# Diagonal scores of a permuted attention formed apart, and where the shared expert's down products go: a six-stage decoder block in fp32 on one core

## The chip, the cores and the metric

One core of a Trainium2 chip runs the whole kernel. The metric is the device time of one execution in microseconds (us). Engines are named as in the profile: PE is TensorE's matrix products, PEld its weight loads, DVE is VectorE, ACT is ScalarE, POOL is GpSimd and SP is SyncE, which here only issues transfers.

## The reference, cut to what matters

The kernel computes two decoder layers for a batch of 4 sequences of 512 tokens and width 128: A (attention, 16 heads), B (attention of small heads to a 77-token context), C (8 GELU experts), D (attention of which only the diagonal weights are used), E (attention to 589 keys) and F (8 SwiGLU experts with one chosen per token, and one shared expert). The change is in D and at the border of D and F:

```python
scale = 1.0 / np.sqrt(hid)                       # hid = 128
Q = (X_embed @ W_q + b_q) * scale ; K = (X_embed @ W_k + b_k) * scale
Q, K, V = (t.reshape(n, heads, l, d) for ...)    # 4, 16, 512, 8: a plain reshape
scores = jnp.einsum('neax,nebx->neab', Q, K)
A = jax.nn.softmax(scores, axis=2)               # over a
diag = jnp.diagonal(A, axis1=2, axis2=3)
out = (diag[..., None] * V).reshape(n, l, hid) @ W_o + b_o
# F, the shared expert, added after the chosen one:
ys = jax.nn.silu(x_ @ w_gate_s.T) * (x_ @ w_up_s.T) @ w_down_s.T
```

A "head" of D is thus 32 tokens by 16 groups of 8 columns. The weight of one key is exp(its own score minus the maximum) over the sum of exp(score minus the maximum).

## The kernel before, in words

Everything for one sequence is held in SBUF, and the four sequences (b = 0 to 3) are worked through one after another, each through A, B, C, D, E. F of sequence b-1 runs beside C and D of sequence b, so D of b = 0 has no expert work beside it, and F of the last sequence runs alone at the end. Each engine has a stream of instructions in a fixed order written out by hand, and semaphores tie the streams together. All products are recorded on line L540 (a helper).

Stage D of one sequence: q, k and v are projected (`qd`, `kd`, `vT`: 128 columns of the model by 512 tokens), q and k are split in a high and a low part, written to DRAM and read back permuted. Then comes a loop over 64 score tiles (`TILES`), four for each of 16 heads e: n = 4e + i. Every 16 tiles make a quarter u (128 tokens), for which q and k are read back anew. For each tile

- PE forms 128 keys by 512 queries in PSUM bank n % 5, and waits for the exponentials of tile n-5 before that;
- DVE takes the negated maximum of a row (`negm`, L1547);
- ACT takes the exponential with that bias and adds up the row (`sums`, L1156); the 512 exponentials go to `ex`;
- after the four tiles of a head, POOL multiplies their first 128 columns by the identity (L510) and folds the halves (L513), and DVE adds up the 64 that are left (`diagonal_sum`, L1514), two heads behind, which gives `diag`. Every fourth head DVE takes 1/sum (L1517), and POOL multiplies `diag` by it (L518) and lays the weights out by tokens (`weights_spread`, L520) in `rr`.

After the loop PE spreads the weights over the 8 columns of a group with four products for each quarter (`spread`, 128x128), DVE multiplies by `vT` (L1573), PE multiplies by `woD`, and DVE adds the residual (L1608). The products are fp32 where the operands are `spread`, `ovT`, gate, up and down, and each such product has two records in the trace; the scores are fp32r, with one record each.

For b > 0 the experts' work stands between the tiles. `SLOTS_F` names 15 tiles (0, 4, 8, 12, 17, 21, 25, 29, 34, 38, 42, 46, 51, 55, 59); at such a tile n PE does a gate product (bank 5) after the score, at n+1 an up product (bank 6), and at every second one, at n+2, the 8 down products (bank 7). ACT does the tanh, DVE `gated` (L1486) after the maximum of tile n+2, `hidden` (L1496) after n+3 and `add_expert` (L1452) after n+4 at every second slot. After the loop come the shared expert's down products in bank 7, which wait for the add of the expert before, its add (L1455) and `experts_stats`, the statistics of F's layer norm (L1198, L1205).

At the start of the kernel a block named setup loads and splits weights. SP issues `plain_loads` in it, and the next block starts for all engines when each has left this one.

Of the kernel before, what the change touches and what calls it, by code (L numbers as in the profile page):

```python
# [9 lines left out]
ALU = mybir.AluOpType  # L10
# [43 lines left out]
    "fold_D": HEADS, "resid_D": 1, "zero_D": 1, "qkv_D": 3, "qk32_D": 2, "hi_D": 2, "lo_D": 2, "scratch0_D": 64, "scratch1_D": 64,  # L54
    "qk0_D": 48, "qk1_D": 48, "qk2_D": 48, "qk3_D": 48, "score_D": TILES, "negmax_D": TILES, "prob_D": TILES, "mask_D": HEADS,
    "dsum_D": HEADS, "rec_D": 4, "w_D": 3, "v_D": 1, "r_D": 3, "r_last_D": 1, "spread_D": 2, "ov_D": 2, "proj_D": 1,
# [6 lines left out]
def build(nc, a):  # L63
    with ExitStack() as ctx:
# [21 lines left out]
        ident, tok_eye, spread = sb("ident", [P, P]), sb("tok_eye", [P, TH]), sb("spread", [P, 4, P])  # L86
        head_mask, expert_no = sb("head_mask", [P, HEADS]), sb("expert_no", [P, EXP])
# [19 lines left out]
        negm, sums, rec, diag = (sb(n, [P, TILES]) for n in ("negm", "sums", "rec", "diag"))  # L107
# [51 lines left out]
        ex0, ex1, dg0, dg1, qd, kd, vT, ovT, rr, xd, *rest = parts(arena, 4 * 640, 4 * 640, *[4 * P] * 2, *[T] * 4, 4 * T, *[T] * 5, 2 * T, 2 * T, T, T)  # L159
# [3 lines left out]
        ex, dg, rr = [ex0, ex1], [v.rearrange("p (i q) -> p i q", i=4) for v in (dg0, dg1)], rr.rearrange("p (i t) -> p i t", i=4)  # L163
# [9 lines left out]
        def weights_spread(u):  # L173

            shape = [P, 4, 4, TH]
            out = rr[:, :, P * u:P * u + P].rearrange("p i (e t) -> p i e t", e=4)
            w = diag[:, 16 * u:16 * u + 16].rearrange("p (e i) -> p i e", i=4)
            return out, w[:, :, :, None].to_broadcast(shape), tok_eye[:][:, None, None, :].to_broadcast(shape)
# [22 lines left out]
        D_ = sigs("D", "fold resid zero qkv qk32 hi lo scratch0 scratch1 qk0 qk1 qk2 qk3 score negmax prob mask dsum rec w v r r_last spread ov proj")  # L201
# [9 lines left out]
        plain_loads = [(t[:], a[n]) for n, t in plain_w.items() if n not in small] + [(spread[:], a["spread"]), (att_wo[:], a["woA"])]  # L211
# [9 lines left out]
        EARLY = 2 * EXP + 2 - len(SLOTS_F)  # L221
        batch = [0]
# [205 lines left out]
        def _(pool):  # L428
# [30 lines left out]
            for b in range(BATCH):  # L459
# [45 lines left out]
                for e in range(HEADS):  # L505
                    pool.wait_ge(D_["prob"], past(D_["prob"]) + 4 * e + 4)
                    if e >= 2:
                        pool.wait_ge(D_["dsum"], past(D_["dsum"]) + e - 1)
                    v = ex[e % 2].rearrange("p (i k) -> p i k", k=640)[:, :, 0:P]
                    nc.gpsimd.tensor_tensor(dg[e % 2], v, ident[:, None, :].to_broadcast([P, 4, P]), ALU.mult).then_inc(D_["mask"], 1)  # L510
                    pool.wait_ge(D_["mask"], past(D_["mask"]) + e + 1)
                    half = dg[e % 2][:, :, 0:P // 2]
                    nc.gpsimd.tensor_tensor(half, half, dg[e % 2][:, :, P // 2:P], ALU.add).then_inc(D_["fold"], 1)  # L513
                    if e % 4 == 1 and e > 1:
                        u = (e - 5) // 4
                        c = slice(16 * u, 16 * u + 16)
                        pool.wait_ge(D_["rec"], past(D_["rec"]) + u + 1)
                        nc.gpsimd.tensor_tensor(diag[:, c], diag[:, c], rec[:, c], ALU.mult).then_inc(D_["w"], 1)  # L518
                        pool.wait_ge(D_["w"], past(D_["w"]) + u + 1)
                        nc.gpsimd.tensor_tensor(*weights_spread(u), ALU.mult).then_inc(D_["r"], 1)  # L520
                if b:
                    expert_inverse_roots()
                inverse_roots(b, 4, veps5, rstd5)
                inverse_roots(b, 5)
# [7 lines left out]
        def _(pe):  # L532
# [372 lines left out]

            def gate_beside(j):
                pe.wait_ge(F_["gated"], past(F_["gated"]) + j)
                gate(j, 5)
# [5 lines left out]
            def down_beside(d):  # L914
                pe.wait_ge(F_["acc"], past(F_["acc"]) + d)
                down(d, 7)

            def diagonal_attention(b, experts):
# [18 lines left out]
                for n in range(TILES):  # L937
# [4 lines left out]
                    if n >= 5:  # L942
                        pe.wait_ge(s["prob"], past(s["prob"]) + n - 4)
                    mm(ps[:, n % 5, :], ks[u % 2][:, e % 4, 4 * i:4 * i + 4, :].rearrange("p c t -> p (c t)"),
                       qs[u % 2][:, :, TH * (e % 4):TH * (e % 4) + TH]).then_inc(s["score"], 1)
                    if experts and n in SLOTS_F:
                        gate_beside(EARLY + SLOTS_F.index(n))
# [6 lines left out]
                if experts:  # L954
                    down_beside(EXP)
                pe.wait_ge(s["prob"], past(s["prob"]) + TILES - 4)
                pe.wait_ge(s["r"], past(s["r"]) + 3)
                for u in range(TT):
                    if u == TT - 1:
                        pe.wait_ge(s["r_last"], past(s["r_last"]) + 1)  # L960
                    for i in range(4):
# [212 lines left out]
        def _(dve):  # L1174
# [416 lines left out]
            for b in range(BATCH):  # L1591
# [23 lines left out]
                if b:  # L1615
                    experts_norm()
# [67 lines left out]
```

## Time and profile before

| | us |
|---|---|
| median of 3 runs | 1846.21 (1844.91 to 1847.32) |
| the profiled execution, its own time | 1846.8 |
| its span in the trace | 1844.4 |
| PE busy (records) | 1629.1, 88% |
| DVE busy | 1359.1, 74% |
| ACT busy | 808.5, 44% |
| POOL busy | 848.2, 46% |
| mean granted clock of TensorE | 0.951 |

The table is read as shares of one whole; the stages have different limits, so the stretches of stage D are looked at one by one. The loop of D runs from 239 to 283 us for b = 0 and from 649 to 727, 1090 to 1169 and 1539 to 1617 us for b = 1 to 3.

### The profile page before, as it was taken

The numbers are of one execution on the slowest core, as the hardware profiler recorded it, in microseconds if no ns is written. First come the engines' busy times: TensorE is split into PE (matmuls) and PEld (weight loads), VectorE is DVE, ScalarE is ACT, GpSimd is POOL, SyncE is SP. The second block draws the span as 40 slices with busy tenths as digits, with TensorE's granted clock in tenths as the row PEclk, the third lists the DMA queues.
The fourth block names the chain that finished last, engine by engine and source line by source line (L and its number), as shares of the span: only waits on it lengthen the run. The fifth ranks groups of instructions, "written<-read, shape, count | busy, mean of one in ns | idle before, by whom it ended". The sixth has DMA issues, their size and how long they took to land.

```text
span 1844.4 us, 23998 instructions
## 1 busy us (share of the span) xinstructions
PE 1629.1 (88%) x9104; PEld 966.6 (52%) x9104; DVE 1359.1 (74%) x2211; ACT 808.5 (44%) x1363; POOL 848.2 (46%) x543
## 2 busy tenths in 40 slices
PE   3998888999997877899998878899999887779988
PEld 2446636455446645544545654645554574464455
DVE  4796686786886678688696679768779567967844
ACT  3442373444542365344443437344445244724421
POOL 2564362664663334266466224346645432516640
PEclk9999957999999999899999989889999998989999
DMA  9000220001000220001000220000100022000000
GB/s 352 1 1 1 84 66 14 1 35 47 1 1 11 92 45 4 19 1 69 12 1 1 80 46 23 19 1 1 69 12 1 1 81 58 12 6 1 1 1 6
DMA packets 30554, 58.90 MB, mean 32 GB/s; under 512 B 19234, under 2 KB 24106, under 8 KB 27881
## 3 DMA queue, kind: packets, MB, share of 16 engines
q1 hardware_dynamic: 29848, 56.61, 9.1%
q8 instruction: 72, 1.18, 0.3%
q0 software_dynamic: 592, 0.77, 0.2%
q14 instruction: 42, 0.34, 0.1%
HBM read 45.84 MB, written 11.53 MB: 31 GB/s over the span
## 4 chain that ended last, share of the span: by engine, by line
PE 66%; DVE 20%; ACT 5%; issue 3%; DMA 1%; POOL 1%; SPq 1%; DVEq 0%; ACTq 0%
PE ps L540 63%; ACT arena L1156 2%; DVE negm L1547 2%; DVE over_sum L1326 2%; DVE minus_max L1318 2%; DVE arena L1331 1%; PE ps L654 1%; PE ps L843 1%; DVE x L1452 1%; DVE arena L1496 1%; DVE arena L1420 1%; ACT arena L1070 1%; DMA arena_r<-k_scratch 1%; DVE arena L1486 1%; DVE negm L1417 1%
## 5 line engine op out<-in xcount | busy, mean ns | idle before, releaser
L457 POOL TENSOR_TENSOR arena<-arena 128x1024 f32<-128x1024 f32 x224 | 545.1, 2433 | 503.1 <-ACT arena L1070 485.6
L540 PE MATMUL ps<-arena_r 64*128 64x512 f32 (+3 forms) x2744 | 551.0, 434 | 33.3 <-DMA arena_r<-k_scratch 23.9
L1070 ACT ACTIVATE arena<-ps 128x1024 f32<-128x1024 f32 (+1 forms) x288 | 294.8, 1023 | 366.6 <-PE ps L540 366.6
L540 PEld LDWEIGHTS ps<-arena_r 64*128 64x128 f32 (+2 forms) x2744 | 260.5, 188 | 325.1 <-issue 137.7
L1318 DVE TENSOR_REDUCE minus_max<-ps 128x2 f32<-128x1024 f32 x224 | 269.6, 1203 | 120.1 <-PE ps L540 119.9
L540 PE MATMUL ps<-arena 128*64 128x512 f32 (+1 forms) x1152 | 298.3, 615 | 0.0
L1326 DVE RECIPROCAL over_sum<-ps 128x256 f32<-128x256 f32 x128 | 221.9, 1742 | 88.4 <-PE ps L540 88.0
L1156 ACT ACTIVATE arena<-ps,negm 128x512 f32<-128x512 f32 x256 | 174.2, 703 | 93.3 <-DVE negm L1547 93.2
L1547 DVE TENSOR_REDUCE negm<-ps 128x1 f32<-128x512 f32 x256 | 165.9, 679 | 45.4 <-PE ps L540 45.4
L510 POOL TENSOR_TENSOR arena<-arena,ident 128x512 f32<-128x512 f32 x64 | 81.5, 1273 | 200.5 <-ACT arena L1156 145.9
L540 PEld LDWEIGHTS ps<-arena 128*64 128x64 f32 (+1 forms) x1152 | 65.6, 136 | 119.9 <-issue 118.7
L540 PE MATMUL ps<-keyh,att_w 128*128 128x512 f32 (+1 forms) x312 | 117.0, 429 | 9.7 <-DVE keyl L1256 9.7
L540 PE MATMUL ps<-arena_r,lift 64*128 64x512 f32 (+1 forms) x576 | 119.9, 412 | 0.0
L540 PE MATMUL ps<-key,gateF 128*128 128x512 f32 x144 | 81.7, 651 | 37.5 <-DVE arena L1486 36.6
L1331 DVE TENSOR_TENSOR arena<-arena,over_sum 128x512 f32<-128x512 f32 x56 | 94.8, 1693 | 0.2
L435 POOL TENSOR_TENSOR rstd<-veps,neg_half 128x2 f32<-128x2 f32 (+1 forms) x52 | 38.3, 755 | 113.7 <-DVE veps L1208 93.4
L540 PEld LDWEIGHTS ps<-keyh,att_w 128*128 128x128 f32 x312 | 65.5, 222 | 38.5 <-issue 18.5
L540 PE MATMUL ps<-key,upF 128*128 128x512 f32 x144 | 82.3, 655 | 2.6 <-DVE arena L1496 1.7
L540 PEld LDWEIGHTS ps<-downF,arena 128*128 128x128 f32 x576 | 71.8, 197 | 22.0 <-issue 10.9
L540 PE MATMUL ps<-w1C_h,wqB_h 128*128 128x512 f32 x324 | 83.1, 410 | 0.0
L540 PE MATMUL ps<-downF,arena 128*128 128x128 f32 x576 | 71.8, 279 | 8.3 <-DVE x L1452 8.3
L493 POOL TENSOR_TENSOR arena<-arena,rec 128x616 f32<-128x616 f32 x32 | 38.7, 1216 | 79.3 <-DVE rec L1426 79.3
(239 smaller groups left out, 2325.2 us busy)
## 6 DMA issues: line engine op xcount, KB each, us to landing
att_w<-w_scratch SPq DMA_DIRECT2D x7, 3072.0 KB, 10.4
arena_r<-q_scratch SPq DMA_DIRECT2D x16, 256.0 KB
arena_r<-k_scratch SPq DMA_DIRECT2D x32, 128.0 KB
w_scratch<-arena SPq DMA_DIRECT2D x1, 3072.0 KB, 14.4
w_scratch<-att_w SPq DMA_DIRECT2D x1, 3072.0 KB, 21.6
att_wo<-woA_dram SPq DMA_DIRECT2D x4, 512.0 KB, 3.3
att_wo<-woE_dram SPq DMA_DIRECT2D x4, 512.0 KB, 11.8
q_scratch<-arena SPq DMA_DIRECT2D x8, 192.0 KB, 2.7
```

Source lines behind the costliest of these rows:

```text
L435: nc.gpsimd.tensor_tensor(root[0:rows, t], eps_var[0:rows, t], neg_half[0:rows, t], ALU.pow).then_inc(rstd_ok, 1)
L457: nc.gpsimd.tensor_tensor(acc[p % 2][0:r], first[0:r], pt[(nk * p + k) % SLOTS][0:r], ALU.add).then_inc(s["padd"], 1)
L493: nc.gpsimd.tensor_tensor(pb[n % 4], pb[n % 4], rec[:, 8 * n:8 * n + 8][:, :, None].to_broadcast([P, 8, CTX]), ALU.mult).then_inc(B_["norm ...
L510: nc.gpsimd.tensor_tensor(dg[e % 2], v, ident[:, None, :].to_broadcast([P, 4, P]), ALU.mult).then_inc(D_["mask"], 1)
L540: return pe.matmul(out, lhsT, rhs, start=start, stop=stop, skip_group_check=True)
L654: ins = pe.transpose(ps[:, 3, tok[q]], minus_max[:, q].rearrange("p hh c -> p (hh c)"), ident[:])
L1070: nc.scalar.activation(pt[i % SLOTS][0:n].rearrange("p (hh t) -> p hh t", hh=2), ps[0:n, 0:2, :], ACT.Exp).then_inc(s["prob"], 1)
L1156: nc.scalar.activation(ex[e % 2][:, T * i:T * i + T], ps[:, n % 5, :], ACT.Exp, bias=negm[:, n:n + 1], accum_out=sums[:, n:n + 1]).then_in ...
L1318: v.tensor_reduce(minus_max[:, q, :, 0], ps[:, 6:8, :], AX, ALU.max, negate=True).then_inc(s["negmax"], 1)
L1326: v.reciprocal(over_sum[:, c], ps[:, 3, c]).then_inc(s["recip"], 1)
L1331: v.tensor_tensor(ZT[p], ZT[p], over_sum[:], ALU.mult).then_inc(s["norm"], 1)
L1547: v.tensor_reduce(negm[:, n:n + 1], ps[:, n % 5, :], AX, ALU.max, negate=True).then_inc(s["negmax"], 1)
```

## The change

The own score of a key is no longer read out of the exponentials. POOL forms `own_qk` = `qd` times `kd` elementwise (once for a sequence), PE adds it up over the 8 columns of each group with a product by `chunk_ones` (a 128x128 block matrix, one more load in setup) and adds the negated maxima, spread over the same columns by four `spread` products of `rn` (the maxima laid out by tokens, on POOL for quarters 0 to 2 and on DVE for the last). That is `own_scores(u)`: five fp32 products into bank 4. ACT takes the exponential of 128 columns (`own_weight(u)`), POOL multiplies by `vT`, PE spreads 1/sum by four products into the same bank (`spread_sums(u)`), and DVE multiplies the two (`weighted_values(u)`). For quarters 0 to 2 this stands in the loop: own_scores after the score of tile 20, 36, 52, own_weight and 1/sum at tile 22, 38, 54, spread_sums after 26, 42, 58, weighted_values at 29, 45, 61. Quarter 3 follows the loop. Score tiles have four banks in place of five. The masks, folds and sums of the diagonal (L510, L513, L514, L518) are gone.

The shared expert's down products go to bank 5, the gates' bank, without the wait for the add before; six of the eight stand ahead of own_scores(3), two behind it. `experts_stats` moves from the end of D to stage E, behind the split of E's keys and ahead of `apply_norm(5, ...)`, and `experts_norm` behind that; POOL's inverse roots are reordered to match.

```diff
+        chunk_ones = sb("chunk_ones", [P, P])
-        plain_loads = [...] + [(spread[:], a["spread"]), (att_wo[:], a["woA"])]
+        plain_loads = [...] + [(spread[:], a["spread"]), (chunk_ones[:], a["chunk_ones"]), (att_wo[:], a["woA"])]
+        OWN_AT, NUM_AT, REC_AT, SPREAD_AT, OV_AT = ([16 * u + 16 + after for u in range(3)] for after in (4, 6, 6, 10, 13))
 # POOL
-                for e in range(HEADS):
-                    pool.wait_ge(D_["prob"], past(D_["prob"]) + 4 * e + 4)
-                    if e >= 2:
-                        pool.wait_ge(D_["dsum"], past(D_["dsum"]) + e - 1)
-                    v = ex[e % 2].rearrange("p (i k) -> p i k", k=640)[:, :, 0:P]
-                    nc.gpsimd.tensor_tensor(dg[e % 2], v, ident[:, None, :].to_broadcast([P, 4, P]), ALU.mult).then_inc(D_["mask"], 1)
-                    ...
+                pool.wait_ge(D_["qk32"], past(D_["qk32"]) + 2)
+                nc.gpsimd.tensor_tensor(own_qk, qd, kd, ALU.mult).then_inc(D_["qk"], 1)
+                pool.wait_ge(D_["v"], past(D_["v"]) + 1)
+                for u in range(TT):
+                    if u < TT - 1:
+                        pool.wait_ge(D_["negmax"], past(D_["negmax"]) + 16 * u + 16)
+                        nc.gpsimd.tensor_tensor(*token_rows(rn, negm, u), ALU.mult).then_inc(D_["rn"], 1)
+                        pool.wait_ge(D_["rec"], past(D_["rec"]) + u + 1)
+                        nc.gpsimd.tensor_tensor(*token_rows(rr, rec, u), ALU.mult).then_inc(D_["r"], 1)
+                    pool.wait_ge(D_["num"], past(D_["num"]) + u + 1)
+                    nc.gpsimd.tensor_tensor(own[:, quarter(u)], own[:, quarter(u)], vT[:, quarter(u)], ALU.mult).then_inc(D_["ev"], 1)
 # PE
+            def own_scores(u):
+                (waits: qk for u = 0, else ov of quarter u-1; then rn or rn_last)
+                mm(ps[:, 4, tok[u]], chunk_ones[:], own_qk[:, tok[u]], stop=False)
+                for i in range(4):
+                    ins = mm(ps[:, 4, tok[u]], spread[:, i, :], rn[:, i, tok[u]], start=False, stop=i == 3)
+                ins.then_inc(s["own"], 1)
+            def spread_sums(u):
+                pe.wait_ge(s["num"], past(s["num"]) + u + 1)
+                (wait: r or r_last)
+                for i in range(4):
+                    ins = mm(ps[:, 4, tok[u]], spread[:, i, :], rr[:, i, tok[u]], start=i == 0, stop=i == 3)
+                ins.then_inc(s["spread"], 1)
-                    if n >= 5:
-                        pe.wait_ge(s["prob"], past(s["prob"]) + n - 4)
-                    mm(ps[:, n % 5, :], ...
+                    if n >= 4:
+                        pe.wait_ge(s["prob"], past(s["prob"]) + n - 3)
+                    mm(ps[:, n % 4, :], ...
+                    if n in OWN_AT:
+                        own_scores(OWN_AT.index(n))
+                    if n in SPREAD_AT:
+                        spread_sums(SPREAD_AT.index(n))
                 if experts:
-                    down_beside(EXP)
-                pe.wait_ge(s["prob"], past(s["prob"]) + TILES - 4)
-                pe.wait_ge(s["r"], past(s["r"]) + 3)
-                for u in range(TT):
-                    ...
+                    down_part(EXP, 5, 0, TT - 1)
+                own_scores(TT - 1)
+                if experts:
+                    down_part(EXP, 5, TT - 1, TT)
+                spread_sums(TT - 1)
 # ACT, after the exponentials of tile 22, 38, 54 and after the loop
+            def own_weight(u):
+                act.wait_ge(D_["own"], past(D_["own"]) + u + 1)
+                nc.scalar.activation(own[:, quarter(u)], ps[:, 4, quarter(u)], ACT.Exp).then_inc(D_["num"], 1)
 # DVE
-                    if e >= 2 and i == 3:
-                        diagonal_sum(e - 2)
+                    if n in REC_AT:
+                        over_sums(REC_AT.index(n)).then_inc(s["rec"], 1)
+                    if n in OV_AT:
+                        weighted_values(OV_AT.index(n))
+                dve.wait_ge(s["negmax"], past(s["negmax"]) + TILES)
+                v.tensor_tensor(*token_rows(rn, negm, TT - 1), ALU.mult).then_inc(s["rn_last"], 1)
+                over_sums(TT - 1).then_inc(s["rec"], 1)
+                dve.wait_ge(s["rec"], past(s["rec"]) + TT)
+                v.tensor_tensor(*token_rows(rr, rec, TT - 1), ALU.mult).then_inc(s["r_last"], 1)
                 if experts:
-                    diagonal_sum(HEADS - 2)
-                    add_expert(EXP)
-                    experts_stats()
-                    ...
+                    add_expert(EXP, 5)
+                weighted_values(TT - 1)
 # DVE, stage E
                 if b:
+                    experts_stats()
+                apply_norm(5, res, x1)
+                if b:
                     experts_norm()
-                apply_norm(5, res, x1)
```

## Rows read from the trace of the kernel before

**Rows 1.** D's loop, b = 0, 1: window, us, PE, PEld, DVE, ACT, POOL busy, PEclk, DMA.

```profile
239.00:283.00 44.00, 42.55 (x72) 19.12 (x71) 43.21 (x81) 43.09 (x128) 33.47 (x36) 0.54 0.15 37
649.00:728.00 79.00, 63.63 (x254) 37.48 (x255) 70.57 (x144) 54.86 (x143) 33.79 (x36) 0.97 0.09 22
```

**Rows 2.** Chain of work, 645 to 745 us (b = 1): shares, then start us, us, what.

```profile
by line: PE ps L540 40.9%; DVE negm L1547 14.4%; DVE x L1452 7.3%; DVE arena L1496 7.1%; issue 6.1%; DVE arena L1486 4.7%; DMA arena_r<-k_scratch 4.4%; DVE diag L1514 2.9%; DVE stats L1198 1.7%; ACT arena L1156 1.4%; POOL rstd L435 1.4%; DV
...
708.64 0.41 DVE diag L1514
...
710.29 4.60 PE ps L540 x23
...
727.69 2.07 PE ps L540 x16
```

**Rows 3.** Timeline of PE, b = 1: start us, us, engine, line, operation [idle before].

```profile
712.69 1.95 PE L540 MATMUL ps<-downF,arena 128*128 128x128 f32 x16
720.10 1.12 PE L540 MATMUL ps<-key,gateF 128*128 128x512 f32 x2 [2.02 <-DVE arena L1486]
```

**Rows 4.** Timeline of DVE, end of D for b = 1.

```profile
725.92 0.68 DVE L1547 TENSOR_REDUCE negm<-ps 128x1 f32<-128x512 f32 x1
726.52 1.12 DVE L1452 SCALAR_TENSOR_TENSOR x<-ps,comb,x 128x128 f32<-128x128 f32 x4
729.78 0.88 DVE L1455 TENSOR_TENSOR x<-ps,x 128x128 f32<-128x128 f32 x4 [1.49 <-PE ps L540]
732.99 0.69 DVE L1570 TENSOR_TENSOR arena<-diag,tok_eye 128x512 f32<-128x512 f32 x1
734.94 0.29 DVE L1573 TENSOR_TENSOR arena<-ps,arena 128x128 f32<-128x128 f32 x1 [0.78 <-PE ps L540]
735.83 0.69 DVE L1608 TENSOR_TENSOR res<-ps,arena 128x512 f32<-128x512 f32 x1 [0.60 <-PE ps L540]
```

**Rows 5.** Timeline, loop of b = 0 and its end.

```profile
242.70 0.50 PE L540 MATMUL ps<-arena_r 128*128 128x512 f32 x1 [0.16 <-ACT arena L1156]
270.04 0.68 ACT L1156 ACTIVATE arena<-ps,negm 128x512 f32<-128x512 f32 x1
270.70 0.69 ACT L1156 ACTIVATE arena<-ps,negm 128x512 f32<-128x512 f32 x1
270.86 0.29 PEld L540 LDWEIGHTS ps<-arena_r 128*128 128x128 f32 x1 [0.38 <-ACT arena L1156]
279.55 2.47 DVE L1547 TENSOR_REDUCE negm<-ps 128x1 f32<-128x512 f32 x4
281.17 4.99 PEld L540 LDWEIGHTS ps<-arena,spread 128*128 128x128 f32 x24 [1.10 <-ACT arena L1156]
286.86 0.97 PEld L540 LDWEIGHTS ps<-arena,spread 128*128 128x128 f32 x8 [0.70 <-DVE arena L1570]
288.95 0.69 DVE L1608 TENSOR_TENSOR res<-ps,arena 128x512 f32<-128x512 f32 x1 [0.60 <-PE ps L540]
```

**Rows 6.** Timeline: first score of b = 1, short operations, and DVE's wait in stage E.

```profile
648.95 0.76 PE L540 MATMUL ps<-arena_r 128*128 128x512 f32 x1 [4.53 <-DMA arena_r<-k_scratch]
18.88 0.29 ACT L269 ACTIVATE wqB_h<-arena 128x128 fp32r<-128x128 f32 x1
683.69 1.07 POOL L520 TENSOR_TENSOR arena<-diag,tok_eye 128x512 f32<-128x512 f32 x1
748.80 0.82 DVE L1279 TENSOR_TENSOR arena_r<-ps,arena_r 128x640 fp32r<-128x640 f32 x1 [3.85 <-ACT arena_r L1035]
```

**Rows 7.** Timeline, start of the kernel: SP's issues and DVE's first instruction behind them.

```profile
21.38 2.76 SPq L254 DMA_DIRECT2D spread<-spread_dram  x1
24.18 0.49 SPq L254 DMA_DIRECT2D att_wo<-woA_dram  x1
24.71 0.76 SPq L256 DMA_DIRECT2D w_scratch<-att_w  x1
25.91 0.43 DVE L351 CAST keyh<-key 128x512 fp32r<-128x512 f32 x1 [3.44 <-PEq L288]
```

More of the change, by code:

```diff
@@ L106, in build @@
         veps5, rstd5 = sb("veps5", [P, TT]), sb("rstd5", [P, TT])
-        negm, sums, rec, diag = (sb(n, [P, TILES]) for n in ("negm", "sums", "rec", "diag"))
+        negm, sums, rec = (sb(n, [P, TILES]) for n in ("negm", "sums", "rec"))
         minus_max, ctx_max = sb("minus_max", [P, TT, 2, DH]), sb("ctx_max", [P, 2, TT])
@@ L200, in build @@
         C_ = sigs("C", "route gin gexp up act down acc")
-        D_ = sigs("D", "fold resid zero qkv qk32 hi lo scratch0 scratch1 qk0 qk1 qk2 qk3 score negmax prob mask dsum rec w v r r_last spread ov proj")
+        D_ = sigs("D", "resid zero qkv qk32 hi lo scratch0 scratch1 qk0 qk1 qk2 qk3 score negmax prob qk rn rn_last own num ev rec v r r_last spread ov proj")
         F_ = sigs("F", "xt x32 route gate up silu gated h down acc var rstd xn")
@@ L210, in build @@
         first_loads += [(plain_w[n][:], a[n]) for n in small]
-        plain_loads = [(t[:], a[n]) for n, t in plain_w.items() if n not in small] + [(spread[:], a["spread"]), (att_wo[:], a["woA"])]
+        plain_loads = [(t[:], a[n]) for n, t in plain_w.items() if n not in small] + [(spread[:], a["spread"]), (chunk_ones[:], a["chunk_ones"]), (att_wo[:], a["woA"])]
         def batch_inputs(one):
@@ L904, in down, with down_part @@
                 ins.then_inc(F_["down"], 1)
+            def down_part(d, bank, t0, t1):
+                pe.wait_ge(F_["h"], past(F_["h"]) + 2 * d + 2)
+                for t in range(t0, t1):
+                    for c in range(2):
+                        ins = mm(ps[:, bank, tok[t]], ht[d % 2][:, c, tok[t]], plain_w["downF"][:, d, c, :], start=c == 0, stop=c == 1)
+                if t1 == TT:
+                    ins.then_inc(F_["down"], 1)
             def gate_beside(j):
@@ L1497, in hidden, with add_expert @@
                                        op0=ALU.mult, op1=ALU.mult).then_inc(f["h"], 1)
[L1499 to L1500 removed]
+            def add_expert(d, bank=7):
+                accumulate(F_, d, x6, x6, bank, weighted=d < EXP)
             def copy_logits():
@@ L1509, in choose, with over_sums, weighted_values @@
                 link(one_hot(comb, 0))
-            def diagonal_sum(d):
-                s = D_
-                dve.wait_ge(s["fold"], past(s["fold"]) + d + 1)
-                v.tensor_reduce(diag[:, 4 * d:4 * d + 4], dg[d % 2][:, :, 0:P // 2], AX, ALU.add).then_inc(s["dsum"], 1)
-                if d % 4 == 3:
-                    c = slice(4 * d - 12, 4 * d + 4)
-                    v.reciprocal(rec[:, c], sums[:, c]).then_inc(s["rec"], 1)
+            def over_sums(u):
+                dve.wait_ge(D_["prob"], past(D_["prob"]) + 16 * u + 16)
+                return v.reciprocal(rec[:, 16 * u:16 * u + 16], sums[:, 16 * u:16 * u + 16])
+            def weighted_values(u):
+                dve.wait_ge(D_["spread"], past(D_["spread"]) + u + 1)
+                dve.wait_ge(D_["ev"], past(D_["ev"]) + u + 1)
+                v.tensor_tensor(ovT[:, quarter(u)], ps[:, 4, quarter(u)], own[:, quarter(u)], ALU.mult).then_inc(D_["ov"], 1)
             def diagonal_attention(b, experts):
@@ L1652 @@
         "ctx": x["ctx_1024"], "cT": x["ctx_1024"].transpose(0, 2, 1),
-        "ident": np.eye(P, dtype=f32), "spread": spread,
+        "ident": np.eye(P, dtype=f32), "spread": spread, "chunk_ones": (part[:, None] // DB == part[None, :] // DB).astype(f32),
         "tok_eye": (part[:, None] % TH == np.arange(TH)[None, :]).astype(f32),
```

78 lines of the change are left out of this document (32 added, 46 removed).

## The prediction

> **What bounds the kernel now.** I read the page's shares first (PE 88%, DVE 74%), then, since stages differ, the windows of D's loop [rows 1]. For b = 0 DVE and ACT are busy for 43.2 and 43.1 of 44 us, and TensorE is granted 0.54 of its clock, almost all of it the lower level (1.2 GHz); its records look full because they are modelled long, but a score needs 0.43 us of streaming in 0.67. For b = 1 DVE is busy for 70.6 of 79 us and PE for 63.6 at clock 0.97. Third came the chain of waits [rows 2]: there a stretch of PE (gate, score, up, score, down, score: 4.60 us) alternates with a stretch of DVE of some 5.1 us, once for every two slots. Neither engine alone is the pacer; what stands in either stretch counts, what stands outside is free. The sum of the diagonal (L1514) is 2.9% of 100 us of that chain, so 2.9 us for a sequence with experts, 0.3 of it behind the loop.
>
> **The change part by part, b = 1 to 3.**
>
> *Loop, removed.* 14 sums of the diagonal leave DVE; 2.6 us of them are in the chain [rows 2]. The reciprocals stay, moved. POOL's masks and folds were off the path of these loops.
>
> *Loop, added.* 27 fp32 products of 128 columns on PE, two records each. The 16 down records take 1.95 us [rows 3], 0.122 each, so own_scores costs 10 x 0.122 = 1.2 us and spread_sums 8 x 0.122 = 1.0. Where they fall decides:
> - own_scores at 36 stands between up (35) and down (36), at 52 between gate (51) and up (52): inside the stretch of 4.60. 1.2 each, in full.
> - spread_sums at 26 stands between gate (25) and up (26): 1.0.
> - own_scores at 20 stands behind the down of 19. DVE still has the maximum of 20 and `hidden`, 1.2 us; then the reciprocal, now at 22, is on DVE's stretch. Walked through: 0.4.
> - spread_sums at 42 stands ahead of gate 42, where PE idles for about 2 us (of such a gate: 2.02 [rows 3]); but it waits for `rr`: 1/sum after tile 38's add, then 1.07 us of POOL [rows 6]. It starts too late to fit wholly: 0.5.
> - at 58 the same gap holds it: 0. If that cover is gone, 1.0.
> - weighted_values, 0.29 us on DVE [rows 4]: twice in its stretch, 0.25 each; at 61 it is free.
>
> Sum: 0.4 + 1.2 + 1.2 + 1.0 + 0.5 + 0 + 0.5 = 4.8, less 2.6: **+2.2 us** for a sequence. Bounds: -2.1 if all products hide, +4.5 if all 6.6 us of them show.
>
> *Four banks for five.* Score n now waits for exponential n-4. With experts between, that one is done over a microsecond before PE comes to it, so 0.
>
> *End of D.* Count from the end of the last maximum, R = 726.60 [rows 4]; the residual starts at 735.83, R + 9.2. In it are the down products, 2.07 us of PE behind an add [rows 2], the shared add 0.88, the statistics, the last sum and the layout 0.69 [rows 4]. After: add of expert 7 to R + 1.0; `rn` laid out, 0.69, R + 1.7; own_scores(3) 1.2 plus 0.15 until it is seen, R + 3.1; ACT's 128 exponentials, 0.29 as in the nearest row [rows 6], R + 3.4; meanwhile the last two down products, R + 3.5; spread_sums 1.0 + 0.15, R + 4.6; in parallel the shared add (R + 3.6 to 4.5) and POOL's product; weighted_values 0.29, the last `woD` product 0.4: R + 5.3. **-3.9 us**. Six of the eight down products run while DVE is at the last tiles and cost nothing.
>
> The statistics are now in E: of the 2.3 us between 730.66 and 732.99 [rows 4] what a sum of 0.3 and two small operations leave, 1.5. They stand ahead of a place where DVE waits for 3.85 us [rows 6]: 0; without that cover, 1.5.
>
> So b = 1 to 3: 3 x (2.2 - 3.9) = **-5.1 us**.
>
> **b = 0.** Removing the sums lets ACT pace: 0.66 for a tile (270.04 to 270.70) in place of a quarter of DVE's round of four maxima, 2.47 [rows 5], and what a sum adds to it, 0.24, or 0.68; with three reciprocals no longer on the pacer's path: -0.9 over the loop. Now the banks matter. From the start S of exponential n-4 (270.04): the weight load of the score that waited for it starts at S + 0.82 (270.86 [rows 5]); the score reaches DVE 0.8 later at the low clock [rows 6]; maximum 0.69 with the hand-over; ready at S + 2.4, needed at S + 2.66. The slack is a quarter of a microsecond, so anything PE does between two scores shows at once. At the low clock 24 `spread` weight loads take 4.99 us [rows 5], 0.208 a record: own_scores 2.1 us, spread_sums 1.7.
> - own_scores: the next score starts at S + 0.85 + 0.43 + 2.1, ACT gets it at S + 4.9, not S + 3.3: 1.6 late. Taken 1.5.
> - spread_sums: waits for POOL's layout besides; 1.0 late at the low clock, 0 at the high one. The burst before it may have raised the clock: 0.5 taken.
> - own_weight on ACT, the pacer: 0.29 less overlap, 0.2.
>
> 3 x 2.2 = 6.6, less 0.9: **+5.7**. Bounds: +0.3 at the high clock (own 0.2, spread 0, ACT 0.2), +7.5 at the low one.
> End: from the last maximum, 282.02, to the residual 288.95 [rows 5] is 6.9 us; by the same steps with a clock partly low it becomes 5.5 (4.2 at the high clock): **-1.4**. Together +4.3.
>
> A page of the Trainium skill bears on this (TensorE: Matmul & The Clock Gate, A second HAM failure mode: psum-queue depth-cycling): cycling through PSUM banks leaves small idle times in which the clock gate swings. The granted 0.54 agrees; by it the four-bank ring would stay low, which would make b = 0 +6.1 rather than +4.3.
>
> **Start.** SP issues one more load. DVE's first instruction of the next block comes 0.4 us after SP's last issue, having waited 3.44 us [rows 7], so SP sets the start. A free issue is 0.49 us, one held by a full queue was 2.76 [rows 7]. The load stands behind that held one: **+0.5**, bound 2.8.
>
> **Sum.** -5.1 + 4.3 + 0.5 = -0.3 us against the profiled execution's 1846.8 (span 1844.4 and 2.4 around it), so 1846.5; the median is 0.6 below that execution, so **1845.9**. I call 0.2% (3.7 us) what a measurement of this kernel can tell from none.
>
> **The rivals.**
> *A, faster: the clock rises in b = 0.* The bursts of own_scores keep PE dense for over 4 us, as did 24 records of spread products, 0.208 each, behind which eight took 0.97 us, 0.121 each [rows 5]: high. Against: at 242.70 a score took 0.50, the high level, and a few us of scores later it was low again [rows 5]; the loop as a whole had 0.54 [rows 1]. If it stays high for most of the loop: b = 0 is 5.4 less in the loop and 1.2 less at the end: 1839. The Trainium skill's page TensorE: Matmul & The Clock Gate (What's actually happening) says that the throttled state is the default and activity releases it, which is this rival's side. Chance 0.2.
>
> *B, faster: DVE paces.* DVE was busy for 89% of the loop and PE for 81% [rows 1], and PE idles 2 us before every second gate. If the products fall in such gaps, each loop is -2.1, the sequences 3 x (-2.1 - 3.9) = -18, with 4.3 + 0.5: 1833. Against: the chain shows PE without a gap for 4.60 us where three of the six groups are put. Chance 0.14.
>
> *C, slower: PE's order makes every product count.* All 27 show: 3 x (4.5 - 3.9) = 1.8; b = 0 at the low clock throughout 7.5 - 1.1 = 6.4; start 0.5: 1846.2 + 8.7 = 1855. It decides from about 1.2 us more per sequence than I sum. For it: spread_sums waits for two other engines, and PE does nothing while it waits; against: the gap before gate 59. Chance 0.22.
>
> *D, the end is not shortened:* the last down products stand behind own_scores(3), and so the shared add. My steps have them apart by 1.4 us without harm; 0.01 for more.
>
> **How the numbers follow.** The forecast, no change that can be told, has 0.43; its own range is 1842 to 1850. A and B give faster 0.34, C and D slower 0.23. The range takes A in whole and most of C, leaves B and the worst of C: 1837 to 1854.
>
> **What would show it.** Right: L1608 of b = 1 starts about 5.3 us after the last maximum; loops of b = 1 to 3 are some 2 us longer; b = 0's is 5 to 6 longer with pauses of ACT of 1.5 us after tiles 20, 36, 52 and a clock near 0.6; DVE's first instruction in the second block near 26.4; DVE's wait of 3.85 in E shrinks to about 2.3. Wrong: loops of b = 1 to 3 shorter than before (B), clock above 0.8 in b = 0 (A), PE's stretches above 6 us at 26, 36 and 52 with DVE idle throughout (C).

## The result and the profile after

| | before | after |
|---|---|---|
| median of 20 runs each, us | 1847.05 | 1841.21 |
| after to before | | 0.9964, 95% interval 0.9955 to 0.9972 |
| profiled execution, us (span) | 1846.8 (1844.4) | 1834.57 (1833.3) |
| busy: PE, DVE, POOL, us | 1629.1, 1359.1, 848.2 | 1630.2, 1351.4, 743.2 |

The change made the kernel faster by 5.8 us, 0.36%. The profiled execution of after is the fastest of its 20, so its trace shows more than that, 12.2 us. One execution of after, at 6101.56 us, was disturbed.

Stage D is cut at rows that both traces have: the start of stage B's residual (stage C lies behind it, in the first stretch), the start of the first maximum, the end of the last, and the start of D's residual. The sizes are differences of these times, in us.

| stretch | b = 0 | b = 1 | b = 2 | b = 3 |
|---|---|---|---|---|
| B's residual to the first maximum, before | 40.98 | 42.40 | 42.38 | 42.30 |
| after | 41.80 | 42.99 | 42.85 | 42.91 |
| the loop of 64 scores, before | 42.88 | 76.86 | 79.67 | 76.98 |
| after | 45.03 | 77.48 | 77.79 | 77.57 |
| last maximum to D's residual, before | 6.92 | 9.22 | 9.23 | 9.23 |
| after | 6.06 | 5.59 | 5.59 | 5.59 |

Together these stretches are 7.8 us shorter; the spans differ by 11.1 us, so 3.3 us lie in the other stages.

The windows of the loops of b = 0 to 2 come first, of before and then of after, as in [rows 1]: window, its length, PE, PEld, DVE, ACT, POOL busy, PEclk, DMA share, GB/s.

```profile
239.14:282.02 42.88, 41.42 (x67) 18.00 (x67) 42.88 (x81) 42.12 (x125) 32.57 (x35) 0.54 0.15 38
649.75:726.61 76.86, 62.58 (x251) 36.52 (x250) 69.18 (x139) 54.09 (x141) 33.79 (x36) 0.97 0.08 22
1090.87:1170.55 79.68, 65.39 (x251) 38.03 (x250) 69.32 (x139) 54.24 (x141) 33.75 (x36) 0.93 0.08 21
```
```profile
241.76:286.79 45.03, 38.59 (x117) 20.41 (x116) 40.90 (x70) 42.81 (x128) 7.68 (x9) 0.82 0.13 36
650.57:728.05 77.48, 68.09 (x309) 43.06 (x309) 66.16 (x129) 54.47 (x144) 7.69 (x9) 0.98 0.08 21
1090.25:1168.05 77.80, 68.40 (x310) 43.12 (x309) 66.17 (x129) 54.48 (x144) 7.69 (x9) 0.98 0.08 21
```

PE has 58 records more, DVE 3 us less. The loops of b = 1 and 3 are 0.6 us longer; that of b = 2 is 1.9 shorter, and the granted clock tells why: 0.93 before, 0.98 after. Inside the loop of before, b = 2, the clock fell twice to the lower level (1.2 GHz):

```profile
1143.00:1146.00 3.00, 3.00 (x9) 1.92 (x8) 2.00 (x5) 2.15 (x6) 1.84 (x2) 0.50 0.00 0
1146.00:1163.00 17.00, 13.21 (x56) 7.80 (x55) 15.52 (x34) 11.70 (x31) 7.29 (x9) 1.00 0.00 0
1163.00:1167.00 4.00, 4.00 (x12) 2.24 (x10) 2.56 (x6) 2.71 (x7) 2.87 (x3) 0.57 0.00 0
```

The pause of PE ahead of the first of them:

```profile
1141.33 1.13 PE L540 MATMUL ps<-key,gateF 128*128 128x512 f32 x2 [2.01 <-DVE arena L1486]
```

Each fall came 0.6 to 1.3 us behind a pause of PE of 2.01 us ahead of a gate. Such a pause alone does not bring it: the loop of b = 1 has two of 2.02 us and no fall. The loop with the two falls is 2.7 us longer than those without.

The end of D of after, b = 1, is the counterpart of [rows 4], first DVE and then PE:

```profile
727.36 0.68 DVE L1583 TENSOR_REDUCE negm<-ps 128x1 f32<-128x512 f32 x1
727.96 1.12 DVE L1487 SCALAR_TENSOR_TENSOR x<-ps,comb,x 128x128 f32<-128x128 f32 x4
729.00 0.68 DVE L1597 TENSOR_TENSOR arena<-negm,tok_eye 128x512 f32<-128x512 f32 x1
731.66 0.88 DVE L1490 TENSOR_TENSOR x<-ps,x 128x128 f32<-128x128 f32 x4 [1.10 <-PE ps L541]
732.74 0.29 DVE L1553 TENSOR_TENSOR arena<-ps,arena 128x128 f32<-128x128 f32 x1 [0.20 <-PE ps L541]
733.63 0.69 DVE L1640 TENSOR_TENSOR res<-ps,arena 128x512 f32<-128x512 f32 x1 [0.60 <-PE ps L541]
```
```profile
727.50 1.60 PE L541 MATMUL ps<-downF,arena 128*128 128x128 f32 x12 [1.14 <-DVE arena L1531]
730.12 1.06 PE L541 MATMUL ps<-arena,spread 128*128 128x128 f32 x8
731.01 0.61 PE L541 MATMUL ps<-downF,arena 128*128 128x128 f32 x4
731.54 1.16 PE L541 MATMUL ps<-arena,spread 128*128 128x128 f32 x8
```

Twelve of the 16 down records of the shared expert run while DVE does the last maximum and the add of expert 7, four between own_scores(3) and spread_sums(3). The residual starts 5.6 us after the last maximum, as against 9.2.

One row changed that I had taken for untouched. Ahead of the first score of b = 1 DVE makes the low parts of q and k; before first, then after with POOL's new product beside them:

```profile
638.76 1.46 DVE L1532 TENSOR_TENSOR arena<-arena 128x512 fp32r<-128x512 f32 x2
```
```profile
639.16 2.35 DVE L1568 TENSOR_TENSOR arena<-arena 128x512 fp32r<-128x512 f32 x2
639.33 1.64 POOL L512 TENSOR_TENSOR arena<-arena 128x512 f32<-128x512 f32 x1 [4.38 <-DVE arena L1565]
```

The two subtractions take 0.9 us longer, all of it in the second (1.59 in place of 0.69); the first, begun before POOL's product, keeps its 0.68. The writes to `k_scratch` and the first score wait for them. The first stretch of the table is 0.5 to 0.8 us longer in each pass of D, but it also holds stage C. Counted from the start of the subtractions the first maximum comes after 11.2 to 11.4 us in place of 10.8 to 11.0: 0.4 to 0.5 in each pass, 1.7 in all.

### The profile page after: what moved, and what is told of

Its sections match the earlier page's. It is cut to its first block, busy times and chain, and to the rows that moved or that the text cites. A ratio compares the mean times of both kernels' runs of the same rounds, so it can differ in the third digit from the quotient of the medians.

```text
span 1833.3 us, 24108 instructions
## 1 busy us (share of the span) xinstructions
PE 1630.2 (89%) x9264; PEld 978.1 (53%) x9264; DVE 1351.4 (74%) x2155; ACT 811.3 (44%) x1379; POOL 743.2 (41%) x435
## 4 chain that ended last, share of the span: by engine, by line
PE 70%; DVE 18%; ACT 4%; issue 3%; DMA 1%; POOL 1%; SPq 0%; DVEq 0%; ACTq 0%
PE ps L541 66%; DVE over_sum L1361 2%; DVE negm L1583 2%; ACT arena L1188 2%; DVE minus_max L1353 2%; DVE arena L1366 1%; PE ps L655 1%; DVE x L1487 1%; PE ps L844 1%; DVE arena L1455 1%; DMA arena_r<-k_scratch 1%; ACT arena L1100 1%; DVE arena L1531 1%; DVE negm L1452 1%; DVE keyl L1291 1%
## 5 line engine op out<-in xcount | busy, mean ns | idle before, releaser
L1366 DVE TENSOR_TENSOR arena<-arena,over_sum 128x512 f32<-128x512 f32 x56 | 99.1, 1770 | 0.2
L517 POOL TENSOR_TENSOR arena<-negm,tok_eye 128x512 f32<-128x512 f32 x12 | 12.9, 1073 | 175.1 <-DVE negm L1583 175.1
```

The source lines that it names most:

```text
L1366: v.tensor_tensor(ZT[p], ZT[p], over_sum[:], ALU.mult).then_inc(s["norm"], 1)
```

## The experiments

All are timed against the kernel before on the same chip. The kernels x1 to x4, x5 to x8 and x9 to x12 share its runs, so medians are compared within such a group and ratios between groups. The time of a step in a loop is worked out from the starts of the 64 maxima.

**1. The shared expert alone** (x1), on the kernel before:

```
-                    down_beside(EXP)              # bank 7, behind the add
+                    down_part(EXP, 5, 0, TT)      # bank 5, no wait for the add
-                    experts_stats()               # at the end of D
+                    experts_stats()               # in E, with experts_norm behind apply_norm
```

> The kernel before with only the shared expert's part of the change: its down products in bank 5 without the wait for the add before, and the statistics in stage E. Theory (the gain is at the ends of D): the down products (2.07 us) and the statistics (1.5 us) leave the path, but the last sum of the diagonal then waits for POOL's last fold, so about 2.0 us for each of b = 1 to 3: 6 us faster than before (ratio 0.9968), b = 0 unchanged. Rival (the diagonal part brings it all): no difference.

Measured: 1842.69 for 1846.0, ratio 0.9986 [0.9976, 0.9996]. The ends of b = 1 to 3 took 7.27 us, so -1.95 each. What comes late there is now POOL's last mask and fold:

```profile
725.49 0.87 DVE L1463 TENSOR_TENSOR x<-ps,x 128x128 f32<-128x128 f32 x4
727.50 0.42 DVE L1522 TENSOR_REDUCE diag<-arena 128x4 f32<-128x256 f32 x1 [1.14 <-POOL arena L513]
```

The gain was 3.3 us, about half of the 6 expected. Part of the 5.9 us at the ends does not reach the total: in this trace the loops of b = 2 and 3 had falls of the clock like those of before, 79.71 and 79.41 us.

**2. The diagonal alone** (x2): the kernel after, with the shared expert's products, bank and statistics as before.

> The changed kernel without the shared expert's part: down products in bank 7 behind the add, statistics at the end of D. Theory: the end of D for b = 1 to 3 is 6.7 us after the last maximum in place of 9.2, the loops with experts cost 0.6 to 1.1 and the start of the loop 0.5, b = 0 costs 2: together 1 to 3 us faster than before (0.9985 to 0.9995). Rival (the products in the loop cost more than their end gives): slower than before by 2 us or more.

Measured: 1846.34 for 1846.0, 1.0004 [0.999, 1.0018]. Ends 8.25 to 8.34, only -0.9 each; loop of b = 0 +3.4, loops of b = 1 to 3 77.59, 77.80, 78.10; first maxima 0.25 to 0.76 later. -0.9 and -1.95 make -2.9, together the two give -3.64: each alone leaves the other's chain as the next to come late. By itself the new diagonal brings no gain that can be told.

**3. POOL's product behind DVE's subtractions** (x3), on the kernel after:

```
-                pool.wait_ge(D_["qk32"], past(D_["qk32"]) + 2)
+                pool.wait_ge(D_["lo"], past(D_["lo"]) + 2)
```

> The changed kernel with one wait altered: POOL's elementwise product of q and k waits until DVE has formed the low parts of q and k, so that it doesn't run beside them. Theory (POOL's product holds up DVE's two subtractions, 2.35 us in place of 1.46, and with them the transfers that the first score waits for): the first maximum of D comes 0.5 us earlier in each of four sequences, 2 us less than the changed kernel, 8 us less than before (0.9957). Rival (the later start of the loop has another cause, a transfer or SP's queue): the same as the changed kernel, 0.9964 to 0.9968, and DVE's two subtractions still take over 2 us.

Measured: 1836.53 for 1846.0, 0.9948 [0.9932, 0.9963]. Both engines are back at their old durations:

```profile
639.57 1.46 DVE L1568 TENSOR_TENSOR arena<-arena 128x512 fp32r<-128x512 f32 x2
641.11 1.27 POOL L512 TENSOR_TENSOR arena<-arena 128x512 f32<-128x512 f32 x1 [5.72 <-DVE arena L1568]
```

The first maxima of b = 1 to 3 come at 42.41, 42.25 and 42.31, as before. That of b = 0 comes at 41.71 (after 41.80, before 40.98), and counted from its subtractions it is only 0.1 us earlier than in after; why b = 0 gained so little is open.

**4. Four banks alone** (x4): the kernel before with `n % 4` for `n % 5`, and the wait for exponential n-4.

> The kernel before with four banks for the score tiles in place of five and nothing else. Theory (a score is formed more than a microsecond ahead where experts stand between, and with 0.25 us to spare in b = 0): loops of b = 1 to 3 unchanged, b = 0 up to 0.5 us longer, ratio 1.0000 to 1.0005. Rival (the fifth bank is what the loop lives on): each loop with experts 0.5 us longer or more, 2 us in all (1.001).

Measured: 1849.38 for 1846.0, 1.0014 [1.0, 1.0028]. Loop of b = 0 +0.50, all of it before tile 13; b = 2 and 3 77.01 and 76.82, unmoved; b = 1 79.59, with two falls of the clock. The median is 3.4 us up, more than the loop of b = 0 explains; the rest is open.

**5 and 6. Other places** (x5; x6 with the late product of x3 too), on the kernel after:

```
-OWN_AT, NUM_AT, REC_AT, SPREAD_AT, OV_AT = ([16 * u + 16 + after for u in range(3)] for after in (4, 6, 6, 10, 13))
+OWN_AT, NUM_AT, REC_AT, SPREAD_AT, OV_AT = [20, 37, 54], [21, 39, 56], [19, 35, 51], [25, 42, 59], [29, 45, 61]
```

> The changed kernel with other places for the products: own_scores after tiles 20, 37 and 54 (each behind the down products), own_weight at 21, 39, 56, 1/sum at 19, 35, 51, spread_sums ahead of the gates of 25, 42 and 59, weighted_values at 29, 45, 61. Theory (a product costs its whole time inside PE's stretch of gate, up and down, and next to nothing behind the down or in the gap before a gate; in the changed kernel 36, 52 and 26 cost 1.45, 1.35 and 0.8): each loop with experts 2.5 to 3.3 us shorter, ratio to before 0.991 to 0.993. Rival (DVE paces the loop and the gain of the sums is all there is): as the changed kernel, 0.9964.

> As x5_places, and POOL's product of q and k after DVE's low parts. Theory: the two gains add, 0.5 us more for each sequence: 0.990 to 0.992. Rival (an earlier start of the loop is eaten by the transfer of the next quarter): as x5_places.

Measured, for 1846.92: x5 1833.82, 0.9931 [0.9911, 0.995], loops 76.05, 76.21, 75.56; x6 1835.99, 0.9927 [0.9906, 0.9948], loops 75.78, 75.70, 75.68. So 1.4 to 2.1 us a loop are gained, less than expected; spread_sums at 25 instead of 26 shows 0.80 of it, the two moved own_scores 1.1 and 0.4; against that stand 0.3 at 43 and up to 0.6 at the first tiles. The place of a product in PE's stretch decides its price. In b = 0 the new places cost more, 48.78 us. The late product was expected to bring x6 another 2 us; its first maxima come 0.3 to 0.5 earlier than in x5, 1.6 in all, but the times do not differ by more than their intervals.

**7. Unread products ahead of b = 0** (x7): 26 before its first score, on the kernel after.

> The changed kernel with 26 products of 512 columns, whose results nobody reads, ahead of the first score of b = 0, while PE waits for the transfers. Theory (the first own_scores of b = 0 costs 2 us because the clock is low, the later ones 0.6): the clock is high when the loop starts; if it stays high until tile 20, that step costs 0.6 and the loop is 1.3 us shorter. Rival (scores alone don't hold the clock, as at 245 us of the kernel before): it falls within a few us, tile 20 costs 2 us again, and the time is that of the changed kernel, 0.9964.

Measured: 1841.05 for 1846.92, 0.9962 [0.9946, 0.9978]. The granted clock was high from 235 to 245 us, then at the lower level to 256, and own_scores at 20 cost 1.97 us again; the loop took 47.97. Here a high clock at the start lasted for 10 us and brought nothing that can be told.

**8. Places, late product and unread products** (x8: 26 for b = 0, 12 for the others).

> x6_places_late with 26 unread products ahead of the first score of b = 0 and 12 for b = 1 to 3. Theory (the first tiles with experts run at the low clock, and PE paces them): 1 to 2 us less for each of b = 1 to 3 than x6_places_late, ratio 0.987 to 0.990. Rival (the clock is low again, or the 12 products, 5.1 us at the low clock, end after the transfers and push the first score back): the same as x6_places_late or up to 0.5 us more for each sequence.

Measured: 1826.95 for 1846.92, 0.9891 [0.9871, 0.991]; loops 48.75, 75.44, 75.42, 75.42. The ratio lies where it was expected, but not for the reason given: the loops of b = 1 to 3 are 0.3 us shorter each than in x6, where 1 to 2 were expected. Against x6 the loops explain 1 us and the first scores 1.4. Most of the rest is in stages that were not touched: A and B of b = 0 -2.3 and of b = 2 and 3 -1.5 each, E of b = 1 and 2 -1.6 and -1.5. These two passes of E spent 13.7 us each at the lower level of the clock in place of 17.1; why the low stretches lie otherwise there is open.

**9. Six banks in b = 0** (x9), on the kernel after:

```
+        RINGS = [0, 1, 2, 3, 5, 6], [0, 1, 2, 3]
+                    ring = RINGS[experts]
-                    if n >= 4:
-                        pe.wait_ge(s["prob"], past(s["prob"]) + n - 3)
+                    if n >= len(ring):
+                        pe.wait_ge(s["prob"], past(s["prob"]) + n - len(ring) + 1)
```

> The kernel after, where the loop of b = 0 cycles its scores through six banks instead of four (0 to 3, 5, 6, which stand unused there), so score n waits for exponential n-6. The loops with experts keep four. Theory: what the short products cost b = 0 (1.97 us each time at the lower clock level, 0.64 at the higher one) is only the missing slack of the four-bank ring; two tiles more are 2 x 0.66 = 1.3 us of it, so the pauses of ACT after tiles 20, 36 and 52 fall under 0.4 us and the four-bank step of 0.50 goes too: the loop of b = 0 takes 43 to 43.6 us, against 45.03 in the profile of after and 46.3 to 48.0 in those of its relatives. In time 2 to 5 us less than after: ratio to the kernel before 0.994 to 0.996. Rival: TensorE at its lower level or ACT's own exponential (it waits for the products itself) is what costs, and the ring is no part of it: 45 to 48 us, ratio as that of after, 0.9964.

Measured: 1839.07 for 1845.49, 0.9961 [0.9948, 0.9974]: the time of after. The total is the rival's, the first pause the theory's. That pause shows the ring's part, since the granted clock was 0.50 from 245 to 255 us in both; ACT after tile 20 in x3 (four banks), then in x9 (six):

```profile
252.92 0.80 ACT L1188 ACTIVATE arena<-ps,negm 128x512 f32<-128x512 f32 x1
255.30 0.69 ACT L1188 ACTIVATE arena<-ps,negm 128x512 f32<-128x512 f32 x1 [1.49 <-DVE negm L1583]
```
```profile
254.67 0.80 ACT L1192 ACTIVATE arena<-ps,negm 128x512 f32<-128x512 f32 x1
255.71 0.69 ACT L1192 ACTIVATE arena<-ps,negm 128x512 f32<-128x512 f32 x1 [0.15 <-DVE negm L1588]
```

From one exponential to the next it is 2.38 us with four banks and 1.04 with six, where the pace is 0.66. So the missing slack is the cause of 1.34 of the 1.7 us. Later in the loop the clock fell at 263 and at 280 us, for 3.4 us each, just where products stood, and there the steps of ACT were 0.84 over its pace after tile 36 and 0.76 after tile 58. The loop took 44.94. Four banks took 47.97 in x3 and x7, whose clock fell for 10.2 us behind the first stretch, and 45.03 in the trace of after, where it had stayed high from 258 to 288. So where the clock fell in both, the loop with six banks is 3 us shorter; the 43 to 43.6 us of the theory did not come.

**10. x8 with six banks in b = 0** (x10).

> The moved places, the late product and the unread products before the first score, together with the six banks in b = 0. If the ring is what costs b = 0, its loop takes 43 to 43.6 us instead of 45 to 49, and the time is 1823 to 1826; if not, 1827 as the same kernel with four banks.

Measured: 1822.55 for 1845.49, 0.9868 [0.9845, 0.989], the lowest here: 1.3% under the kernel before, where after is 0.4% under it; its interval and that of x8 overlap. The trace is of the slowest of its five executions (1817.97 to 1826.45). The loops of b = 0 and 1:

```profile
238.19:283.16 44.97, 35.42 (x117) 21.08 (x115) 39.72 (x70) 42.84 (x128) 7.83 (x9) 0.85 0.15 37
648.37:722.18 73.81, 65.92 (x309) 42.61 (x308) 66.52 (x129) 54.37 (x144) 7.82 (x9) 1.00 0.09 23
```

b = 0 gains 3.8 us on x8, though it stays over the 43 to 43.6 of the theory. The 73.81 of b = 1 goes with a clock that is high from the first tile on; b = 2 and 3 took 75.44 and 75.43.

**11. The products alone** (x11): x4 with, for b = 1 to 3,

```
+                    if experts and n in (20, 26, 36, 42, 52, 58):
+                        for i in range(5 if n in (20, 36, 52) else 4):
+                            mm(ps[:, 4, 0:P], ident[:], plain_w["woD"][:])
```

> The kernel before with four banks in D, and in the loops with experts 27 further fp32 products of 128 columns whose result nobody reads: five behind score 20, 36 and 52, four behind score 26, 42 and 58, with no wait. The sums of the diagonal, the banks of the experts and the end of D are as before. It separates TensorE's share of the new work from all else. Theory (each product counts where it stands in TensorE's stretch): 36 and 52 cost 1.2 to 1.4 us each, 26 some 0.8, 20 and 42 under 0.3, 58 nothing: 3.4 to 4.2 us a loop against an undisturbed loop of 76.9 us, so 80.3 to 81.1. The second theory, that denser TensorE work keeps the granted clock up: none of the three loops has a stretch at the lower level, where the kernel before and its relatives had one in 4 of 9 loops at 2.7 us each. In time about +11 us from the products, less up to 4 from the clock: ratio 1.004 to 1.007. Rival (VectorE's gaps hide the products, the gain of the profile after is not the clock): loops within 1.5 us of 76.9, with clock drops as before, ratio 1.000 to 1.003.

Measured: 1850.69 for 1845.49, 1.0043 [1.0018, 1.0068]. The loops of b = 1 and 2:

```profile
644.87:723.90 79.03, 68.24 (x305) 42.75 (x304) 69.30 (x139) 54.29 (x141) 33.84 (x36) 0.97 0.08 21
1088.68:1167.67 78.99, 68.20 (x305) 42.74 (x304) 69.29 (x139) 54.23 (x141) 33.82 (x36) 0.97 0.08 21
```

The products cost 2.5 us by steps: 0.37 at 26, 1.12 at 36, 1.02 at 52, nothing at 20, 42 and 58; with the first tiles 2.1 to 2.5 a loop, neither the 3.4 to 4.2 of the theory nor under the rival's 1.5. What own_scores and spread_sums cost more in the kernel after (1.45, 1.35 and 0.80 at the same places) is left to waits and DVE's part, which no run separates. No loop had a fall of the clock. The trace is of the second fastest of ten executions, which lie between 1846.62 and 1867.40; what made the slowest slow is open.

**12. POOL's product alone** (x12), on the kernel before:

```
+                pool.wait_ge(D_["qk32"], past(D_["qk32"]) + 2)
+                nc.gpsimd.tensor_tensor(ovT, qd, kd, ALU.mult)
```

> The kernel before, with one thing added: POOL multiplies the biased q and k (128x512 each) as in the kernel after, into a buffer nobody reads then. Theory (the two engines disturb each other): DVE's two subtractions beside it (1.39 to 1.46 us each) take 2.3 us, POOL's product 1.6 to 1.7, and the first score comes 0.5 to 0.8 us later in each of the four passes of D: about +2.4 us, ratio 1.0010 to 1.0020. Rival (the late first score of the kernel after comes from another part of the change): durations 1.39 and 1.46, first score unmoved, ratio 1.000.

Measured: 1853.21 for 1845.49, 1.0043 [1.0028, 1.0057]. The rows of b = 1 are those of the theory:

```profile
636.48 2.35 DVE L1534 TENSOR_TENSOR arena<-arena 128x512 fp32r<-128x512 f32 x2
636.64 1.64 POOL L506 TENSOR_TENSOR arena<-arena 128x512 f32<-128x512 f32 x1 [4.24 <-DVE arena L1531]
```

The first maxima come 0.35, 0.87, 0.70 and 1.13 us later, 3.0 in all; 1.6 of it stands behind the start of the subtractions. In x3, which takes the same thing away, that part is 1.9 us shorter than in after, and its ratio is 0.0016 lower, 3 us, with intervals that overlap. The mechanism and its size are shown. The median of x12 is 7.7 up, though, and the remaining 5 us or so are open. In x12's trace the loops of b = 2 and 3 had falls of the clock (79.92, 79.91).

## Why the prediction was right in its range and missed in its forecast

The time lay inside 1837 to 1854, but the likeliest case, no change that can be told, was not it: the kernel became faster by 0.36%. By the forecast's own terms, in the profile of after:

- **Loops of b = 1 to 3, +2.2 each forecast; +0.6 to +0.9 measured** against undisturbed loops of before. This is the step that failed, and in it the term for the removed sums, taken from their share of the chain: 2.6 forecast. The steps show ten sums on the path at 0.33 each and one at 0.11, 3.6 us with the moved reciprocals. Added: own_scores 1.45 and 1.35 at 36 and 52 (1.2 each forecast), 0.16 at 20 (0.4), spread_sums 0.80 at 26 (1.0), 0.11 at 42 and 0.16 a tile later (0.5), 0 at 58 (0), weighted_values 0.2 twice (0.25). A further 0.33 shows at tile 60, which just undoes the sum removed at 59, and 0.2 in small steps; so 5.0 in all, against 4.8 forecast. From tile 3 on every one of the three loops is thus longer by the same 1.41 us. The first three steps are 0.5 to 0.8 us shorter, which the forecast did not have: the lower level of the clock, in which each of these loops begins, ended 3.1 to 3.8 us behind the first maximum in after and 4.8 to 5.0 in the loops of before compared here. The reasoning from PE's stretches held: where a product stands between gate and down, DVE waits for it; spread at 26 and own at 36 of b = 1:

```profile
681.39 1.05 PE L541 MATMUL ps<-arena,spread 128*128 128x128 f32 x8
693.19 1.06 PE L541 MATMUL ps<-arena,spread 128*128 128x128 f32 x8
694.08 1.95 PE L541 MATMUL ps<-downF,arena 128*128 128x128 f32 x16
```
```profile
683.59 0.69 DVE L1583 TENSOR_REDUCE negm<-ps 128x1 f32<-128x512 f32 x1 [1.05 <-PE ps L541]
696.31 0.69 DVE L1583 TENSOR_REDUCE negm<-ps 128x1 f32<-128x512 f32 x1 [1.31 <-PE ps L541]
```

- **The clock in these loops, not in the forecast.** Of 12 loops with experts in kernels without the products (before, x1, x4, x12) six had two falls each and were 2.5 to 3.2 us longer than the undisturbed loops of their own trace; of 30 loops in the ten kernels with them, x11 among them, none. x11 has only the products, and none of its three loops fell, which alone could be chance. The position of a loop against the clock settles more: from the end of the low stretch at the loop's start to the maximum of tile 10, ahead of every product, the six loops that fell had 9.36 to 9.87 us and the other six 9.03 to 9.31. Of the loops with products 17 lie between 9.36 and 9.87, two of x11's among them, and none fell. So it is the products that do it. What they change on PE is in the rows too: every fall came within 1.6 us behind a pause of 1.94 to 2.02 us, and with the products no pause behind tile 4 is over 1.51; that this is the way is likely, but no run tries it alone. The gain is about 4 us for three loops, an estimate: half of them at 2.7.
- **End of D, -3.9 forecast, -3.64 measured** for b = 1 to 3, in the order of steps forecast; rival D did not occur. For b = 0: -1.4 forecast, -0.86 measured.
- **Loop of b = 0, +5.7 forecast**: +2.15 in the profile of after, +3.4 (x2) and +5.1 (x3, x7) in its relatives. A pause of 1.5 us of ACT after tile 20 was seen as forecast; at 36 and 52 it came only where the clock was at the lower level, and was 0.2 where it was high. spread_sums, 0.5 each in the forecast, cost ACT nothing at the places of after. Rival A holds in part: granted 0.82 over that loop instead of 0.54. The products raise it, for x4, with four banks and no products, had 0.50, and the kernels with products in this loop 0.69 to 0.85. Of the rule on cycling through PSUM banks that I had cited (the Trainium skill, TensorE: Matmul & The Clock Gate, A second HAM failure mode: psum-queue depth-cycling) the trace of after bears out the swings, but not my reading that the four-bank ring would stay low; it did so only without the products, in x4 and x11.
- **Four banks with experts, 0**: shown by x4. In b = 0 the ring alone cost 0.50.
- **The first score, 0 forecast, +0.4 to +0.5 measured** behind the subtractions in each pass, 1.7 in all (2.5 with what stage C adds in this trace). I had costed POOL's product by its own duration and not by what stands beside it. The page GPSIMD Engine Reference of the Trainium skill (Specifications) lists POOL's SBUF interfaces as shared with VectorE, with contention for DVE instructions that have two SBUF inputs; these rows agree, and they give the price.
- **Start, +0.5**: the added issue took 0.48 us on SP, but a later start is not seen. DVE's first instruction of that block is at 25.35 us, before at 25.91, and between 24.92 and 26.99 in the other traces: below what a run can tell.
- **Statistics in E, 0**: right, for E of b = 1 and 2 is not longer with them (165.6 and 165.7 us in x3) than without (165.8 and 165.9 in x2), with the same time at the lower level of the clock. The wait of 3.85 [rows 6] shrank to 1.13, further than the 2.3 forecast. About 1.6 of it is the statistics' own time; the other 1.2 is that DVE's work behind the wait comes 11.76 us after D's residual in place of 12.97. For b = 2 the wait was still 2.63:

```profile
745.39 0.82 DVE L1314 TENSOR_TENSOR arena_r<-ps,arena_r 128x640 fp32r<-128x640 f32 x1 [1.13 <-ACT arena_r L1065]
```

- **Rival B** is refuted by undisturbed loops that did not become shorter, **rival C** by the products at 20, 42 and 58, which were nearly free.
- **Luck.** In the traces the stretches of D came out at -7.8 us where the forecast has -0.8. The time lay inside the range because the range was made wide enough for rival A, not because the sum held.

The sum of what was shown: loops 3 x 0.7, b = 0 +2.2 to +5.1, ends -11.8, first scores +1.7 to +2.5, clock -4: an estimate of -6 to -10, beside the 5.8 measured. The forecast erred on both sides, and the larger errors, the loops and the clock, were on the side of caution.

## What to carry to other kernels

Short products between the long ones cost what their place costs: the same 10 records were 1.45 us ahead of a down product that DVE waits for, and 0.16 behind one; try places before counting records. Before handing an elementwise product to POOL, look at what DVE does beside it: with two SBUF operands on both sides, the DVE instruction that starts behind POOL's waits and POOL's takes longer too, and a wait that starts POOL later gives it back. Two parallel chains that end together must be shortened together: here -1.95 and -0.9 alone, -3.64 both.

## What the runs showed of the hardware that was not expected

- Two DVE subtractions of 128x512 with both operands in SBUF: 1.46 us alone, 2.35 beside a POOL product of the same size, which itself went from 1.27 to 1.64. The first, begun 0.16 us ahead of POOL's, kept 0.68; the second went from 0.69 to 1.59.
- TensorE's granted clock fell for 3 to 4 us, twice a loop, in 6 of 12 loops of the kernels without the products, each time within 1.6 us behind a pause of PE of 1.94 to 2.02 us; in none of 30 with them. The 54 more records of x11 cost 2.1 to 2.5 us a loop, and the falls that they keep away 2.5 to 3.2 in a loop that has them.
- Two more banks in the ring took 1.34 us off the first pause of ACT at the same low clock. In b = 0 the clock fell again later both with six banks (for 6.8 us in x9 and x10) and with four (for 10.2 to 13.6 us in x3 and x5 to x8); the trace of after, without such a fall, is the exception.
- Stage E of b = 0 to 2, from D's residual to E's, took 163.3 to 167.8 us in these traces and followed the time at the lower level: 163.3 to 164.0 with 10.2 us of it, 167.7 to 167.8 with 20.5. That spread of 4.5 us is nearly the whole effect of the change.
- Medians moved by 5 to 7 us more than the stages touched, in x8 and x12, with low stretches at other places. A gain under 0.3% in this kernel has to be read from the stages.
